# Second norm and expert gates worked out in smaller groups, last experts' second layer in other buffers, zeros on TensorE ahead of the first queries

## What was changed

Ahead of the first queries TensorE multiplies zeros, 32 matmuls of 128x512, as soon as VectorE has cleared a tile for them. The first group of the second norm moves one batch ahead, and its tokens are normalised, turned and split during the scores of the last batch; the second group is cut in two (batches 4 and 5, then 6 and 7). The router of the first half runs inside the last softmax. Best groups, best experts and gates are worked out for each half of the tokens by itself, those of the first half between the steps of the second norm. The squares of the shared slices go from GpSimd to ScalarE, and the low parts of the first weights are made during batches 3 to 5. The last two experts keep their second-layer weights in the first layer's buffers and their activations in those of the turned tokens, and wait for layer one to be done instead of for an earlier layer two.

```diff
@@ tensor
-            pe.wait_ge(consts_loaded, 16)
...
+                    if b == B - 1 and n in (3, 7):
+                        pe.wait_ge(t1_copied, FILLS * B)
+                        turn_tokens(n // 4)
...
+            pe.wait_ge(zeros_ready, 1)
+            for n in range(WARM_UP):          # WARM_UP = 32
+                pe.matmul(ps[:, 5, :], zeros[:, 0:P], zeros[:, :], start=True, stop=True)
...
-                if n == 3:
+                if n == 4:
                     pe.wait_ge(s_reduced, KV * B)
-                    turn_tokens(0)
-                if n == 4:
+                    pe.wait_ge(wr_ready, 1)
+                    router(0)
+                if n == 5:
                     turn_values(last_b - 1)
                 if n == 6:
                     values(last_b, 0)
-            turn_tokens(1)
-            values(last_b, 1)
-            turn_values(last_b)
-            pe.wait_ge(wr_ready, 1)
-            pe.wait_ge(probs_ready, KV * B)
-            router(0)
-            layer1(0, -2, 0)
             pe.wait_ge(fold_loaded, 16)
             turn_logits(0)
-            pe.wait_ge(attT_ready, B)
+            layer1(0, -2, 0)
+            values(last_b, 1)
+            pe.wait_ge(t2_copied, KVH * B)
             layer1(0, -1, 0)
+            turn_values(last_b)
             turn_tokens(2)
+            layer1(0, 0, 0)
+            pe.wait_ge(att_ready, B)
+            layer1(0, 1, 0)
             turn_tokens(3)
-            pe.wait_ge(t2_copied, KVH * B)
-            layer1(0, 0, 0)
             router(1)
             layer1(0, -2, 1)
             turn_logits(1)
-            pe.wait_ge(att_ready, B)
-            layer1(0, 1, 0)
             for j in range(1 - SHARED, AHEAD - SHARED):
                 layer1(0, j, 1)
+            layer1(0, 2, 0)
             pe.wait_ge(logit_ready, 2)
             layer2(0, -2)
-            layer1(0, 2, 0)
-
-            pe.wait_ge(gate_ready, 1)
+
+            pe.wait_ge(gate_ready, 2)
@@ scalar
+            def shared_act(e):
+
+                eng.wait_ge(relu_half_done, e + 1)
+                eng.wait_ge(relu_done, e + 1)
+                eng.activation(act[e][:, :], hid[:, e, :], ACT.Square).then_inc(act_done, 1)
...
+                if at_end(i, j):
+                    eng.wait_ge(l1_done, ALL)
+                else:
+                    wait_reuse(eng, l2_done, e - 1)
+                eng.activation(act_parts(i, j)[0], act[j % 2][:, :], ACT.Copy).then_inc(act_hi_ready, 1)
@@ helpers
+        def at_end(i, j):
+
+            return isinstance(i, int) and expert(i, j) >= ALL - 2
+
+        def w2_parts(i, j):
+
+            if at_end(i, j):
+                return w1_hi[j % 2], w1_lo[j % 2]
+            return w2_hi[j % 2], w2_lo[j % 2]
+
+        def act_parts(i, j):
+
+            if at_end(i, j):
+                return xT_hi[:, j % 2, :], xT_lo[:, j % 2, :]
+            return act_hi[j % 2][:, :], act_lo[j % 2][:, :]
@@ vector
-            tokens(0, B // 2, 1)
-            statistics(B - 3)
-            finish(B - 2)
-            statistics(B - 2)
-            xT_lo_of(0)
-            xT_lo_of(1)
-            finish(B - 1)
-            statistics(B - 1)
-            normalise(B // 2, B, 2)
-            xT_lo_of(2)
-            xT_lo_of(3)
...
+            xT_lo_of(1)
+            statistics(B - 3)
+            variance_of(B // 2, B - 2)
+            newton(1, slice(B // 2, B - 2), 2, ln2_ready)
+            for b in range(B // 2, B - 2):
+                tokens(b, 2)
+            finish(B - 2)
+            statistics(B - 2)
             dve.wait_ge(br_loaded, 16)
             dve.wait_ge(cleared, 4)
-            for h in range(2):
-                group_scores(h)
...
+            logits(0)
+            group_scores(0)
+            finish(B - 1)
+            xT_lo_of(2)
+            statistics(B - 1)
+            variance_of(B - 2, B)
+            best_groups(0)
+            newton(1, slice(B - 2, B), 3, ln2_ready)
+            for b in range(B - 2, B):
+                tokens(b, 3)
+            best_experts(0)
+            xT_lo_of(3)
+            gates_of(0)
+            logits(1)
+            group_scores(1)
+            best_groups(1)
+            best_experts(1)
+            gates_of(1)
```

More of the change, by code:

```diff
@@ L29 @@
 KVH = KV // KV4
+WARM_UP = 32
 KEY_TILES = 3
@@ L76, in xattn_moe_kernel @@
         warm = sb("warm", [P, 1])
+        zeros = sb("zeros", [P, HALF], F32R)
         x_all = sb("x_all", [P, B, E_DIM])
@@ L147, in xattn_moe_kernel @@
         att_out = ps[:, 7, :].rearrange("p (m w) -> p m w", w=VW // KVH)
-        XT_BANK = (0, 1, 2, 0)
-        LOGIT_BANK = (3, 1)
+        XT_BANK = (4, 4, 0, 2)
+        LOGIT_BANK = (0, 3)
+        AHEAD_BANK = (4, 6, 5, 7)
         x_loaded = [sem(f"x_loaded{n}") for n in range(2)]
@@ L403, in attention @@
                         values(b - 1, 0)
-            pe.wait_ge(consts_loaded, 16)
[L406 to L409, removed]
+                    if b == B - 1 and n in (3, 7):
+                        pe.wait_ge(t1_copied, FILLS * B)
+                        turn_tokens(n // 4)
             def turn_tokens(n):
+                wait_reuse(pe, xT_ready, n if n < 2 else 0)
                 for m in range(2):
@@ L419, in turn_tokens @@
                 last.then_inc(xT_done, 1)
+            pe.wait_ge(zeros_ready, 1)
+            for n in range(WARM_UP):
+                pe.matmul(ps[:, 5, :], zeros[:, 0:P], zeros[:, :], start=True, stop=True)
+            pe.wait_ge(consts_loaded, 16)
+            pe.wait_ge(cleared, 2)
+            queries(0, 0, 0)
+            for b in range(B):
+                attention(b)
             def router(h):
@@ L436, in turn_logits @@
                 for b in range(B // 2 * h, B // 2 * (h + 1)):
-                    last = pe.matmul(ps[:, 3, b * EXPERTS:(b + 1) * EXPERTS], logitT[:, b * P:(b + 1) * P], fold[:, :],
+                    last = pe.matmul(ps[:, 1, b * EXPERTS:(b + 1) * EXPERTS], logitT[:, b * P:(b + 1) * P], fold[:, :],
                                      start=True, stop=True)
@@ L449, in layer1 @@
                     pe.wait_ge(relu_half_done, e + 1)
-                bank = 4 + e if halves else 4 + 2 * (j % 2) + h
+                bank = AHEAD_BANK[e] if halves else 4 + 2 * (j % 2) + h
                 toks = slice(h * HALF, (h + 1) * HALF)
@@ L475, in layer2 @@
             def layer2(i, j):
-                e, p = expert(i, j), j % 2
+                e = expert(i, j)
+                whi, wlo = w2_parts(i, j)
+                ahi, alo = act_parts(i, j)
                 pe.wait_ge(w2_ready, e + 1)
@@ L484, in layer2 @@
                     for c in range(C):
-                        for k, (w, a) in enumerate(((w2_hi, act_hi), (w2_hi, act_lo), (w2_lo, act_hi))):
-                            last = pe.matmul(ps[:, 2 * c + h, :], w[p][:, c, :], a[p][:, toks],
+                        for k, (w, a) in enumerate(((whi, ahi), (whi, alo), (wlo, ahi))):
+                            last = pe.matmul(ps[:, 2 * c + h, :], w[:, c, :], a[:, toks],
                                              start=first and k == 0, stop=final and k == 2)
@@ L614, in attention @@
                     copy_queries(b + 1, 1 - p, 0)
+                if b == B - 1:
+                    xT_hi_of(0)
                 weights_of(b - 1, range(4, 5))
@@ L623, in attention, with xT_hi_of @@
                     q_hi_of(0 if b == 1 else 2)
+                if b == B - 1:
+                    w1_hi_of(0, 0)
+                    xT_hi_of(1)
+            def xT_hi_of(n):
+                eng.wait_ge(xT_done, n + 1)
+                eng.activation(xT_hi[:, :, 2 * n * P:2 * (n + 1) * P].rearrange("p c (m t) -> p m c t", m=2),
+                               ps[:, XT_BANK[n], :].rearrange("p (m c t) -> p m c t", m=2, c=C), ACT.Copy).then_inc(xT_hi_ready, 1)
             def w1_hi_of(i, j):
                 eng.wait_ge(w1_loaded[j % 2], 16 * (turn(i, j) + 1))
-                if not goes_by_halves(i, j):
+                if isinstance(i, int) and AHEAD <= expert(i, j) < AHEAD + 2:
+                    eng.wait_ge(l1_done, expert(i, j) - AHEAD + 1)
+                elif not goes_by_halves(i, j):
                     eng.wait_ge(l1_done, expert(i, j) - 1)
@@ L648, in relu_half_of @@
                 eng.wait_ge(done, e + 1)
-                eng.activation(hid[:, e, h * HALF:(h + 1) * HALF], ps[:, 4 + e, :], ACT.Relu).then_inc(ready, 1)
+                eng.activation(hid[:, e, h * HALF:(h + 1) * HALF], ps[:, AHEAD_BANK[e], :], ACT.Relu).then_inc(ready, 1)
+            def shared_act(e):
+                eng.wait_ge(relu_half_done, e + 1)
+                eng.wait_ge(relu_done, e + 1)
+                eng.activation(act[e][:, :], hid[:, e, :], ACT.Square).then_inc(act_done, 1)
             def square_of(i, j):
@@ L715, in _ @@
             values_of(B - 2)
[L716 to L719, removed]
+            weights_of(B - 1, range(3, 6))
+            logitT_of(0)
+            weights_of(B - 1, range(6, KV))
+            expz_of(0)
```

(148 more changed lines are left out.)

45 lines of the change are left out of this document (9 added, 36 removed).

## What the kernel has to compute

```python
x = x + xattn(layernorm(x), ctx, ctx)    # 8 batches x 128 tokens x 256; 32 query heads of 8, 8 key heads
x = x + ffn(layernorm(x))

def ffn(h):                              # 1024 tokens
    s = sigmoid(h @ Wr.T + br)           # 32 experts in 8 groups of 4
    group_w = top_k(s by groups, 2).sum(-1)
    masked = s where the group is in top_k(group_w, 4), else 0
    idx = top_k(masked, 6); w = 2.5 * s[idx] / (sum(s[idx]) + 1e-20)
    moe = sum over e of gate[:, e] * (square(relu(h @ W1[e].T)) @ W2[e].T)   # 256 -> 128 -> 256
    return square(relu(h @ Ws1.T)) @ Ws2.T + moe
```

## Where the time went without the edit

| | |
|---|---|
| median time | 308.36 us |
| the profiled execution | 308.44 us, span 305.9 us |
| mean granted TensorE clock | 0.989 of full speed |
| TensorE busy | 276.9 us (91%) |
| VectorE / ScalarE / GpSimd busy | 177.8 / 192.3 / 104.6 us |
| first TensorE instruction | at 11.03 us |
| attention, passage, experts | about 11 to 93, 93 to 138, 138 to 302 us |

### Its profile

The page is one execution under the profiler, slowest core; times in us unless marked ns, Lnnn a source line. Parts: engine busy times, 40 slices in busy tenths (PEclk is TensorE's granted clock), DMA queues, the critical chain, the costliest instruction groups (busy, mean ns, idle before and its releaser), DMA issues.

```text
span 305.9 us, 4314 instructions
## 1 busy us (share of the span) xinstructions
PE 276.9 (91%) x1296; PEld 205.9 (67%) x1296; DVE 177.8 (58%) x298; ACT 192.3 (63%) x304; POOL 104.6 (34%) x170
## 2 busy tenths in 40 slices
PE   0479889999997895999999999999999999999894
PEld 0246546666445673778888888888888888888674
DVE  2957767777845879148455355464553544634554
ACT  4187778888883453468665765666657656666431
POOL 2673363222455154027323332233223322330220
PEclk9999999999999799899999999999999999999999
DMA  6700000000001101266544344353352444562103
GB/s 205 291 4 22 11 20 16 17 15 6 2 6 57 42 2 34 53 204 217 180 131 176 104 166 140 118 186 110 123 183 105 154 155 118 171 245 103 33 1 137
DMA packets 18572, 31.09 MB, mean 102 GB/s; under 512 B 2912, under 2 KB 13280, under 8 KB 18432
## 3 DMA queue, kind: packets, MB, share of 16 engines
q1 hardware_dynamic: 18416, 30.68, 30.8%
q10 hardware_dynamic: 144, 0.26, 0.2%
HBM read 28.96 MB, written 1.18 MB: 99 GB/s over the span
## 4 chain that ended last, share of the span: by engine, by line
PE 78%; DVE 10%; ACT 4%; DMA 3%; issue 2%; POOL 1%; DVEq 0%; SPq 0%; ACTq 0%; POOLq 0%
PE ps L486 28%; PE ps L456 26%; PE ps L339 6%; PE ps L371 5%; PE ps L358 5%; PE ps L325 3%; PE ps L349 2%; DMA gate_bc<-gate_scratch 2%; DMA x_all<-x_in 1%; PE ps L380 1%; DVE act_lo L1042 1%; DVE act L1038 1%; DVE gsum L989 1%; ACT k_parts L670 1%; DVE shift L842 1%
## 5 line engine op out<-in xcount | busy, mean ns | idle before, releaser
L1042 DVE TENSOR_TENSOR act_lo<-act,act_hi 128x1024 fp32r<-128x1024 f32 x33 | 40.6, 1231 | 71.3 <-ACT act_hi L661 71.3
L486 PE MATMUL ps<-act_hi,w_hi 128*128 128x512 f32 x136 | 53.6, 394 | 1.9 <-DVE act_lo L1042 1.7
L842 DVE TENSOR_REDUCE shift<-ps 128x4 f32<-128x512 f32 x64 | 43.4, 688 | 18.9 <-PE ps L339 17.9
L486 PE MATMUL ps<-act_lo,w_hi 128*128 128x512 f32 x136 | 53.3, 392 | 0.0
L1038 DVE TENSOR_TENSOR act<-probs,gate_bc 128x1024 f32<-128x1024 f32 x30 | 45.2, 1506 | 13.9 <-DMA gate_bc<-gate_scratch 10.5
L486 PE MATMUL ps<-act_hi,w_lo 128*128 128x512 f32 x136 | 52.9, 389 | 0.0
L1136 POOL TENSOR_TENSOR w_lo<-w_raw,w_hi 128x256 fp32r<-128x256 f32 x32 | 29.9, 936 | 64.3 <-ACT w_hi L631 64.3
L456 PE MATMUL ps<-xT_hi,w_hi 128*128 128x512 f32 x128 | 51.2, 400 | 0.0
L456 PE MATMUL ps<-xT_lo,w_hi 128*128 128x512 f32 x128 | 50.9, 398 | 0.0
L456 PE MATMUL ps<-xT_hi,w_lo 128*128 128x512 f32 x128 | 50.8, 397 | 0.0
L1141 POOL TENSOR_TENSOR w_lo<-w_raw,w_hi 128x256 fp32r<-128x256 f32 x34 | 26.7, 784 | 61.9 <-ACT w_hi L636 61.9
(11 more groups left out here) (124 smaller groups left out, 343.2 us busy)
## 6 DMA issues: line engine op xcount, KB each, us to landing
gate_bc<-gate_scratch SPq DMA_DIRECT2D x30, 512.0 KB, 4.0
w_raw<-w_in SPq DMA_DIRECT2D x68, 128.0 KB, 2.0
v_all<-v_in SPq DMA_DIRECT2D x1, 1024.0 KB, 10.4
krep<-gate_scratch SPq DMA_DIRECT2D x2, 512.0 KB, 4.7
out<-x_all SPq DMA_DIRECT2D x4, 256.0 KB, 2.3
x_all<-x_in SPq DMA_DIRECT2D x1, 768.0 KB, 6.7
krep<-krep_in SPq DMA_DIRECT2D x1, 768.0 KB, 8.1
k_pad<-k_hi SPq DMA_DIRECT2D x48, 16.0 KB, 1.8
```

What stands on the lines that cost most here:

```text
L486: last = pe.matmul(ps[:, 2 * c + h, :], w[p][:, c, :], a[p][:, toks], start=first and k == 0, stop=final and k == 2)
L842: dve.tensor_reduce(shift[:, n, :], ps[:, n % 2, :].rearrange("p (k t) -> p k t", k=KV4), AX_X, ALU.max, negate=True).then_inc(s_reduced, 1)
L1042: dve.tensor_tensor(act_lo[j % 2][:, :], act[j % 2][:, :], act_hi[j % 2][:, :].bitcast(F32), ALU.subtract) \
```

## On the chip

The kernel now needs 1.1% less time.

The changed kernel takes 304.19 us (median of 4 runs, 304.02 to 304.67) against 308.27 us before (median of 4). The ratio is 0.9892, 95% interval 0.9851 to 0.9932: about 3 to 4 us, where 8 were forecast. A second set of runs of the same kernel gave 304.26 us against 307.69 us, ratio 0.9888 (0.9840 to 0.9936).

The account below looks back on a forecast made before the run. TensorE was taken to bound the kernel nearly everywhere except the start, the passage to the experts and the last two experts. Sum: 308.4 - 5 (passage) - 1.8 (start) - 1.2 (end) = 300.4 us, range 296.5 to 304.5.

Parts of the forecast that it names:

- the passage between attention and experts: Passage to the experts: TensorE's waits for gates (3.5 us) and normalised tokens (2.1 us), with slow clock after; gives 5 us.
- the gates come about 5 us earlier: Passage: about 9 us of VectorE's chain stay after the last logits, so gates come about 5 us earlier.
- TensorE would still wait a little for the gates: Passage: TensorE runs out of other work earlier too, and still waits a little for the gates.
- The last logits come little earlier: Before the gates: last logits hang on the last batch's residual and come earlier by no more than 1 us.
- 9 us of group work after the last logits: VectorE, last logits to gates: of 13.2 us, about 9 us remain after the last logits when worked by halves.
- The chain back from the gates to the first gated layer two is as long as before: From gates to first gated layer two: the chain of store and read back keeps its length.
- The start, 1.8 us: Start: zeros raise TensorE's clock before the queries; about eight links at 0.3 us each, counted as 1.8 us for possible clock falls.
- The tail, 1.2 us: Last two experts: the 1.1 us wait for act_lo near the end goes, 1.2 us with its small follower.

Follow-up runs that it names:

- the kernel with all edits: Changed kernel with low parts of expert 4's and expert 3's first weights earlier and last tokens ahead of first half's best groups: 301.03 us, ratio 0.9749.

## Afterwards

### Why the prediction was right in its direction and wrong in its size

The forecast was 300.4 us: 5 us from the passage between attention and experts, 1.8 from the start, 1.2 from the tail. Measured were 304.2 us, 3 to 4 us faster (3.3 by the ratio to before, 0.9892); the range of 296.5 to 304.5 just holds the time, but the gain is less than half of the 8 us.

**The main cause: TensorE came to the gates late, behind weights that GpSimd made late.** The change lets VectorE have the gates at 117.4 us instead of 121.9, but in TensorE's list layer one of expert 4 now stands ahead of layer two of the first shared slice. The low part of its weights is queued on GpSimd behind that slice's low activations, which take 2.35 us and themselves wait for two passes of ScalarE of 1.06 us. TensorE stood 3.44 us for it, ran most of the next ten matmuls 0.43 us apart instead of 0.23, and turned the gates at 121.04. With only these weights made one place earlier on ScalarE and GpSimd, the kernel took 301.07 us (0.9803 of the time before, against 0.9892: 2.7 us less, with intervals that overlap slightly), TensorE turned the gates 0.05 us after VectorE had them, and the stretch from the second router call to the first gated layer two fell from 30.93 us to 27.41 us (32.81 before the change). With best groups of the first half moved behind the last tokens as well, which left these stretches as they were, it took 300.63 us against 304.26 for the changed kernel measured together with it, with intervals apart. In three profiles with the weights earlier, the passage from the turning of batch 5's values to the first gated layer two was 53.4 to 53.5 us, 4.2 to 4.3 us less than before and most of the 5 us that were forecast; in a fourth, with expert 3's weights earlier too, it was 54.3 us. With the wait kept and filled with matmuls of zeros, after which the clock was not low, the stretch was 29.42 us and the time 302.64: 2.0 us are the wait, 1.5 us the clock.

**The step that failed: "the gates come about 5 us earlier ... The passage gives 5 us."** Its first half was right: the gates came 4.5 us earlier, 1.0 of which is the shift of the start. Its second half took TensorE's arrival to follow them. The passage gave 2.2 us in the first profile and 0.5 in the second (57.7 us before, 55.6 and 57.3 after, from the turning of batch 5's values to the first gated layer two). I had said that TensorE would still wait a little for the gates; it waited for none, because another wait came first. I had priced the removed waits and VectorE's chain, and not gone through what each matmul in the new order needs from GpSimd and ScalarE.

**The last logits come little earlier: right.** They were taken at 107.4 us instead of 108.7, and 1.0 of that is the shift of the start. (The logits are the router's outputs, one per token and expert.) The last tokens are held by a chain of their own. Taking away the wait of 2.5 us that stands ahead of them, for expert 3's weights, left the kernel at 304.62 us (ratio to before 0.9878, against 0.9892), as a wait of 2.2 us for the tokens took its place. VectorE's work on the first half was laid in front, as I had said; moving it behind the tokens made nothing earlier as long as TensorE stood for expert 3. What remains of the token chain when both are moved (0.7 us in one profile) was masked by a fall of the clock behind it, so how much of it could be had stays open.

**9 us of group work after the last logits: right in kind.** It was 10.0 us (107.42 to 117.40) instead of 13.2. One step of it, the masking of 128x128 elements, took 2.48 us instead of 0.29, since it began when GpSimd was at work on the low activations. That loss is not new: before the change another step, the sum of the best pairs, stood in the same place and took 2.28 us instead of 0.19, so the 13.2 us held it too. It cost nothing in the changed kernel, whose gates were done 3.6 us before TensorE came to them; with expert 4's weights earlier, where the two meet within 0.05 us, it may cost time, which no run tested.

**The chain back from the gates to the first gated layer two is as long as before: about right.** It was 13.7 us from the turning (121.04 to 134.78) against 15.6 before (121.93 to 137.56). Of the difference 1.4 us are the turning and the next layer one, which ran at the lower clock before, and 0.5 us is a shorter wait for the low activations at its end (0.17 us instead of 0.63). So the way through the store and the read-back and TensorE's own work beside it end almost together. This stretch is not where the gain was lost: with expert 4's weights made earlier it was 13.8 us again, and its end moved with its start.

**The start, 1.8 us: about right, and uncertain.** The zeros take 9.87 us, the queries begin at 11.15 us instead of 11.03, and the first links then run at full clock. But the clock fell again, in the first profile after a pause of TensorE of 1.67 us that ended at 21.2, in the second already at 14.9, and was 0.50 from 20 to 25 us in both. In the first profile the turning of batch 0's values came 1.0 us earlier; without the zeros the kernel took 306.15 us, 0.6% or 1.8 us more. The fall takes some of the gain back: in one profile, that of the kernel with expert 4's weights earlier, a pause of 1.66 us at the same place left the clock at 1.00, and batch 0's values were turned 2.65 us earlier than before the change (34.49 against 37.14).

**The tail, 1.2 us: about right.** The last experts' layer two no longer waits 1.10 us for its low activations, and a wait of 0.34 us is left for the low part of the weights; from the first gated layer two to the end it is 0.8 to 1.0 us less in each profile with the change (168.3 us before, 167.4 to 167.5 after).

### What to carry to other kernels

When a change puts work of one engine earlier, take each instruction in its new place and ask which queue makes its last operand and what stands ahead of it there. A wait that ends a chain is worth its length only if no second wait stands behind the same place: here gates that were 4.5 us earlier moved TensorE by 0.9 us. And judge a fix by a stretch between landmarks, in several profiles: a wait's name and one total time both misled here.

### What the runs showed of the hardware

- After which idle time TensorE's clock falls is not the same from execution to execution. A pause of 1.66 to 1.67 us at about 20 us took it to 0.50 in the first profile of the changed kernel and left it at 1.00 in that of the kernel with expert 4's weights earlier. The wait of 2.48 us for expert 3 left the clock at 1.00 in the first profile of the changed kernel and took it to 0.66 from 100 to 105 us in the second; each such fall cost 1.4 us (24.6 against 26.0 us from the turning of batch 5's values to the second router call). A wait of 1.42 to 1.44 us ahead of layer two did not bring it down in three profiles, but behind waits of 1.32 and 1.96 us it fell at 104.2 us in the kernel with all edits; the one of 3.44 us did in three of the four profiles that have it, and not in the fourth, where the clock had been low until 109 us. Executions of one kernel differ by up to 4 us (298.90 us at a mean granted clock of 0.991, 302.96 at 0.977). The Trainium skill, TensorE: Matmul & The Clock Gate, Part 1, says that how many matmuls run at the lower clock at a kernel's start varies between runs of one kernel. The traces agree in kind: the start stage of the changed kernel fell to the lower clock at 14.9 us in one profile and behind 19.6 us in another.
- A granted clock that reads 1.00 does not by itself show the higher level: before the change it reads 1.00 in every stretch from 10 to 25 us, while the score matmuls of 128x512 there take 0.76 to 0.80 us, against 0.47 at 27.34. Durations have to be looked at as well.
- Steps of VectorE with two inputs in SBUF were held up while GpSimd worked on the low activations, an operation with two inputs in SBUF too. The masking took 2.48 us beside GpSimd's 2.35 us (112.07 to 114.42) and 0.29 us in the other half; in the kernel with both experts' weights made earlier and the last tokens moved ahead, another step fell into that place and took 2.00 us, and before the change a third took 2.28 us beside GpSimd's 2.40. The Trainium skill, SBUF — State Buffer, Who interferes with whom and SBUF: two separate sides, says of the port pair of the two engines that whoever starts first holds it for the whole instruction; the traces agree, as VectorE's operation ended 0.15 us after GpSimd's in the first case. The second case in the timeline of its kernel, where the step ends at 116.80, 0.15 us after GpSimd's 116.65:

```profile
114.27 2.38 POOL L1301 TENSOR_TENSOR act_lo<-act,act_hi 128x1024 fp32r<-128x1024 f32 x1 [6.06 <-ACT act_hi L710]
...
114.80 2.00 DVE L1073 SCALAR_TENSOR_TENSOR chosen<-eleft,score 128x128 f32<-128x128 f32 x1
```

And the third, before the change, beside GpSimd's 2.40 us that began at 111.48:

```profile
111.43 0.19 DVE L988 TENSOR_TENSOR second<-second,third 128x32 f32<-128x32 f32 x1
111.66 2.28 DVE L989 TENSOR_TENSOR gsum<-best,second 128x32 f32<-128x32 f32 x1
```
